# A decoder layer whose inputs are turned and permuted by the host, with a new order of units

### What is the reference?

```python
x = layernorm(x + attn(x))             # causal, with biases bq, bk, bv, bo
x = layernorm(x + xattn(x, ctx, mask)) # mask: key j is masked for token i where True
x = layernorm(x + ffn(x))
# attn:  q, k, v = x @ W + b; softmax over q k^T / 4, causal; (probs @ v) @ Wo + bo
# xattn: Q = x @ w_q.T, K = ctx @ w_k.T, V = ctx @ w_v.T; out @ w_o.T
# ffn:   bitlinear(silu(bitlinear(x, w_gate)) * bitlinear(x, w_up), w_down)
def weight_quant(w):
    scale = 1.0 / clip(mean(abs(w)), 1e-05)
    return clip(round(w * scale), -1.0, 1.0) / scale
def act_quant(x):
    scale = 127.0 / clip(max(abs(x), axis=-1), 1e-05)
    return clip(round(x * scale), -128.0, 127.0) / scale
def bitlinear(x, w):
    return einsum('bsi,oi->bso', act_quant(x), weight_quant(w))
```

### Which lines change?

The host passes x also turned, ctx, the mask and all cross and feed-forward weights turned, and the columns of Wq, Wk and their biases in the order of the stacks. They are loaded to where their turned copies stood. The units that turned them, ScalarE's copies out of PSUM, and VectorE's rearranging copies of the weights are gone. The next x is loaded over xT once its readers are done. The cast of the ternary weights to bfloat16 was done by ScalarE in the copy from PSUM and is now done by GpSimd from SBUF. ORDER is a new string (only its first line is shown).

```diff
 ORDER = (
-    "r01r6sr5r01sr6sr5r6sgw3r5w6m01gm23m45r6m01gw3gm45m01r6fm23w5m01m23w6fm01m45r3w2fm01a45w6r3m01a45fffacm23m01a"
+    "r0sr1sr2sr3r4r5gsr6m01m23r4m56m01ggm23m45gm01r6m23m45m01r6m23a45m01xm23a01m56awa34a12aa56a34m01am56fsom23oa0"
...
-    def crossing():
-        return [Unit("xwT", 0, n, "act") for n in range(4)] + [Unit("maskT", 0, 0, "act")]
-
     def weights():
         units = [Unit("abs", 0, n) for n in range(3)] + [Unit("wsum", 0, 0, "dve")]
-        for n in range(2):
-            units += [Unit("tern", 0, n)] + [Unit("wT", 0, (n, d, f), "act") for d in range(CC) for f in range(FH)]
-        units += [Unit("tern", 0, 2)] + [Unit("wdT", 0, (o, f), "act") for o in range(CC) for f in range(FH)]
-        return units
+        return units + [Unit("tern", 0, n) for n in range(3)]
     def context(b):
-        return ([Unit("ctxT", b, 0, "act")] + [Unit("k2", b, e, "dve") for e in range(CC)]
-                + [Unit("v2", b, 0, "dve")])
+        return [Unit("k2", b, e, "dve") for e in range(CC)] + [Unit("v2", b, 0, "dve")]
...
-    first = [Unit("xT", 0, (0, 0), "act")] + [Unit("kq", 0, 0, "act")]
-    for n in range(1, NP):
+    first = []
+    for n in range(NP):
         first += [Unit("kq", 0, n, "act")]
-        first += [Unit("xT", 0, (0, 1), "act")] if n == 1 else []
         first += [Unit("v", 0, t, "dve") for t in tiles(n - SLOTS + 1)[::2]] if n in (SLOTS - 1, SLOTS) else []
-    chains = {"a": [], "o": [], "m": [], "r": first, "s": [Unit("split", 0, n) for n in range(NP)], "p": [], "w": crossing() + context(0) + weights(),
+    chains = {"a": [], "o": [], "m": [], "r": first, "s": [Unit("split", 0, n) for n in range(NP)], "p": [], "w": [Unit("maskT", 0, 0)] + context(0) + weights(),
               "g": [Unit("move", 0, i) for i in moves],
               "f": [Unit("ffn_load", 0, (n, i)) for n in range(3) for i in range(QUARTERS)], "x": [], "e": [], "b": [], "c": [], "t": [], "u": [], "v": []}
     for b in range(NB):
         chains["b"] += [Unit("bias", b, c) for c in range(QC)]
         chains["t"] += [Unit("store", b, r) for r in range(len(parts(b)))]
         if b:
-            chains["r"] += [Unit("xT", b, (0, h), "act") for h in range(QC)]
...
-            sp.dma_start(y[:, 0:TH, :], x_v[0, :, 0:TH, :]).then_inc(first_loaded[0], 16)
-            sp.dma_start(xw[1][:], Wk.rearrange("(c p) n -> p c n", p=P)).then_inc(kq_loaded[1], 16)
-            sp.dma_start(xw[0][:], Wq.rearrange("(c p) n -> p c n", p=P)).then_inc(kq_loaded[0], 16)
-            sp.dma_start(y[:, TH:TB, :], x_v[0, :, TH:TB, :]).then_inc(first_loaded[1], 16)
-            load_bias(sp, bq_c, bq, bias_loaded[0])
+            sp.dma_start(xT[:, 0], xT_v[0, 0]).then_inc(first_loaded[0], 16)
+            sp.dma_start(wq[:], Wq.rearrange("(c p) n -> p c n", p=P)).then_inc(kq_loaded[0], 16)
+            sp.dma_start(xT[:, 1], xT_v[0, 1]).then_inc(first_loaded[1], 16)
             sp.dma_start(wv[:], Wv.rearrange("(c p) n -> p c n", p=P)).then_inc(v_loaded, 16)
             sp.dma_start(bv_b[:], bv.partition_broadcast(P)).then_inc(v_loaded, 16)
-            for dst, src in zip(xraw[0:2], (Xq, Xk)):
-                sp.dma_start(dst.rearrange("p (c n) -> p c n", c=CC),
-                             src.rearrange("(c p) n -> p c n", p=P)).then_inc(xw_loaded[0], 16)
             for r in range(2):
-                sp.dma_start(ctx_t[r * TK:(r + 1) * TK, :], ctx[0]).then_inc(ctx_loaded, 16)
-            sp.dma_start(mask_raw.rearrange("p (t k) -> p t k", k=TK),
-                         mask[0, 0].rearrange("(t p) k -> p t k", p=P)).then_inc(mask_loaded, 16)
+                sp.dma_start(ctxT[:, :, r * TK:(r + 1) * TK], ctxT_v[0]).then_inc(ctx_loaded, 16)
+            for dst, src in zip(xw, (Xq, Xk, Xv, Xo)):
+                sp.dma_start(dst[:], src.rearrange("(c p) n -> p c n", p=P)).then_inc(xw_loaded, 16)
+            sp.dma_start(mask_raw, mask_turned).then_inc(mask_loaded, 16)
...
-            sp.wait_ge(unit_ready, find["xT", 0, (0, QC - 1)].ready)
-            for dst, src in zip(xraw[2:4], (Xv, Xo)):
-                sp.dma_start(dst.rearrange("p (c n) -> p c n", c=CC),
-                             src.rearrange("(c p) n -> p c n", p=P)).then_inc(xw_loaded[1], 16)
...
-                    if half(u.b, u.idx) > QC:
-                        before = (u.b, 0) if u.idx else (u.b - 1, 1)
-                        sp.wait_ge(unit_ready, find["xT", before[0], (0, before[1])].ready)
-                    sp.dma_start(x_next[:], x_v[u.b, :, u.idx * TH:(u.idx + 1) * TH, :]).then_inc(x_loaded, 16)
+                    h = u.idx
+                    readers = [find["kq", u.b - 1, n] for n in range(NP) if pieces[n][2] == h] + [find["v", u.b - 1, t] for t in tiles(h)[::2]]
+                    sp.wait_ge(unit_ready, max(v.ready for v in readers))
+                    sp.dma_start(xT[:, h], xT_v[u.b, h]).then_inc(x_loaded[h], 16)
...
+                if u.kind == "tern":
+                    n = u.idx
+                    pool.wait_ge(tern_ready, n + 1)
+                    pool.tensor_scalar((gateT, upT, downT)[n][:].rearrange("p c n -> p (c n)"), raw[n], -ROUND, 1.0, ALU.add, ALU.mult
+                                       ).then_inc(tern_cast, 1)
...
-                if kind == "xT":
-                    h = u.idx[1]
-                    if b == 0:
-                        if h == 0:
-                            stir(u, 13)
-                        pe.wait_ge(first_loaded[h], 16)
-                        mm = turn(u, [y[:, t, d * P:(d + 1) * P] for d in range(CC) for t in tiles(h)])
-                    else:
-                        pe.wait_ge(x_loaded, 16 * ((b - 1) * QC + h + 1))
-                        mm = turn(u, [x_next[:, i, d * P:(d + 1) * P] for d in range(CC) for i in range(TH)])
-                elif kind == "kq":
+                if kind == "kq":
                     t, e, h = pieces[u.idx]
                     if b == 0 and u.idx == 0:
-                        stir(u, 12)
-                    if b == 0 and u.idx < 2:
-                        pe.wait_ge(columns_ready, u.idx + 1)
-                    pe.wait_ge(act_taken, find["xT", b, (0, h)].taken)
+                        stir(u, 16)
+                    if b == 0:
+                        pe.wait_ge(kq_loaded[1 - t], 16)
+                        pe.wait_ge(first_loaded[h], 16)
+                    else:
+                        pe.wait_ge(x_loaded[h], 16 * b)
                     for d in range(CC):
...
-                elif kind == "xwT":
-                    pe.wait_ge(xw_loaded[u.idx // 2], 32)
-                    src = xraw[u.idx].rearrange("p (c n) -> p c n", c=CC)
-                    for d in range(CC):
-                        for e in range(CC):
-                            at = d * C + e * P
-                            mm = pe.transpose(ps[:, k, at:at + P], src[:, e, d * P:(d + 1) * P], ident[:])
-                elif kind == "maskT":
-                    pe.wait_ge(mask_ready, 1)
-                    pe.wait_ge(consts_ready, 1)
-                    for rows in four:
-                        for t in range(TB):
-                            mm = pe.transpose(bank_h(k)[rows, t * P:(t + 1) * P], mask_h[:, t * TK:(t + 1) * TK], ident_h[:])
...
-                elif kind == "wT":
-                    n, d, f = u.idx
-                    pe.wait_ge(tern_ready, n + 1)
-                    src = raw[n].rearrange("p (f d) -> p f d", f=FC)
-                    mm = turn_whole(u, [src[:, f * TH + i, d * P:(d + 1) * P] for i in range(TH)])
-                elif kind == "wdT":
-                    o, f = u.idx
-                    pe.wait_ge(tern_ready, 3)
-                    src = raw[2].rearrange("p (o f) -> p o f", o=CC)
-                    mm = turn_whole(u, [src[:, o, (f * TH + i) * P:(f * TH + i + 1) * P] for i in range(TH)])
-                elif kind == "ctxT":
+                elif kind == "k2":
                     pe.wait_ge(ctx_loaded, 32 * (b + 1))
-                    for d in range(CC):
-                        mm = pe.transpose(ps[:, k, d * P:(d + 1) * P], ctx_t[:, d * P:(d + 1) * P], ident[:])
-                elif kind == "k2":
-                    pe.wait_ge(act_taken, find["ctxT", b, 0].taken)
+                    if b == 0:
+                        pe.wait_ge(xw_loaded, 64)
...
+                    if b == 0:
+                        pe.wait_ge(tern_cast, 1 if kind == "gate" else 2)
...
-                elif kind == "ctxT":
-                    ins = act.activation(ctxT[:].rearrange("p d k -> p (d k)"), ps[:, k, 0:CC * P], ACT.Copy)
-                elif kind == "xwT":
-                    ins = act.activation(xw[u.idx][:].rearrange("p d e -> p (d e)"), ps[:, k, :], ACT.Copy)
-                elif kind == "maskT":
-                    for dst, rows in ((maskT[four[0], :], four[0]), (q_mask[four[0], 1, :], four[0]), (q_mask[four[1], 0, :], four[1])):
-                        ins = act.activation(dst, bank_h(k)[rows, :], ACT.Copy)
```

(145 more changed lines are left out.)

46 lines of the change are left out of this document (5 added, 41 removed).

### Where does the old version spend its time?

How to read it: one execution, slowest core, us unless ns; L and a number is a source line. 1 busy time by engine, 2 the same in 40 slices (tenths; PEclk the granted TensorE clock), 3 DMA queues, 4 the chain that set the end, 5 groups by cost and what they waited for, 6 DMA issues and landing times.

```text
span 890.5 us, 22275 instructions
## 1 busy us (share of the span) xinstructions
PE 831.7 (93%) x8451; PEld 395.1 (44%) x8451; DVE 676.6 (76%) x1185; ACT 603.3 (68%) x790; POOL 381.8 (43%) x618
## 2 busy tenths in 40 slices
PE   7989999899999999999999999999999999998875
PEld 4633345344554434534454343543535443445533
DVE  5988798558877699877897679774798857836588
ACT  3477876357875588565776569756596559964485
POOL 5632264554343355533443644552523413353244
PEclk9999999999999999999999999999999999999999
DMA  6643124210320211130221012120120100010001
GB/s 166 178 143 89 38 58 123 71 38 13 97 73 5 57 37 35 45 84 1 73 61 49 24 28 59 43 66 18 45 67 1 49 2 2 2 49 1 2 1 49
DMA packets 51176, 45.46 MB, mean 51 GB/s; under 512 B 11138, under 2 KB 49794, under 8 KB 51074
## 3 DMA queue, kind: packets, MB, share of 16 engines
q1 hardware_dynamic: 47298, 39.31, 16.2%
q0 software_dynamic: 1536, 3.15, 1.5%
q10 hardware_dynamic: 2240, 1.58, 0.7%
HBM read 14.49 MB, written 4.19 MB: 21 GB/s over the span
## 4 chain that ended last, share of the span: by engine, by line
PE 81%; DVE 8%; ACT 6%; issue 3%; POOL 1%; ACTq 1%; POOLq 0%; DVEq 0%
PE ps L1051 16%; PE ps L1036 14%; PE ps L824 10%; PE ps L1010 8%; PE ps L849 6%; PE ps L984 5%; PE ps L916 3%; DVE shift L1385 3%; ACT probs L1173 3%; PE ps L994 3%; PE ps L813 2%; PE ps L945 2%; PE ps L799 2%; PE ps L940 2%; PE ps L957 2%
## 5 line engine op out<-in xcount | busy, mean ns | idle before, releaser
L1173 ACT ACTIVATE probs<-ps 128x1024 f32<-128x1024 f32 (+3 forms) x384 | 297.5, 810 | 127.9 <-PE ps L1036 125.0
L1385 DVE TENSOR_REDUCE shift<-ps 128x2 f32<-128x1024 f32 (+2 forms) x224 | 250.0, 1145 | 52.9 <-PE ps L1010 27.1
L1036 PE MATMUL ps<-q_stack,k_stack 64*128 64x512 bf16 (+3 forms) x1536 | 179.3, 326 | 9.8 <-ACT probs L1173 4.1
L708 POOL TENSOR_SCALAR_AFFINE_SELECT probs<-probs 128x512 f32<-128x512 f32 x128 | 81.1, 638 | 213.3 <-ACT probs L1173 212.7
L1051 PE MATMUL ps<-probs,v_aug 128*32 128x512 f32 (+3 forms) x1536 | 159.3, 499 | 0.4 <-POOL probs L708 0.3
L1010 PE MATMUL ps<-k_stack,q_stack 64*128 64x512 bf16 (+3 forms) x768 | 119.0, 327 | 10.5 <-ACT probs L1173 4.7
L1385 DVE TENSOR_REDUCE shift_h<-ps 128x4 bf16<-128x512 f32 (+2 forms) x96 | 98.1, 1046 | 20.1 <-PE ps L1017 19.6
L1036 PEld LDWEIGHTS ps<-q_stack,k_stack 64*128 64x128 bf16 x1536 | 54.1, 94 | 113.2 <-issue 36.7
L1010 PEld LDWEIGHTS ps<-k_stack,q_stack 64*128 64x128 bf16 x768 | 39.4, 93 | 109.1 <-ACT probs L1173 37.8
L1298 DVE TENSOR_REDUCE shift<-ps 128x8 bf16<-128x512 f32 x64 | 40.6, 685 | 26.7 <-PE ps L926 26.5
L1051 PEld LDWEIGHTS ps<-probs,v_aug 128*32 128x32 f32 x1536 | 33.6, 108 | 48.7 <-issue 37.3
(11 more groups left out here) (209 smaller groups left out, 1441.7 us busy)
## 6 DMA issues: line engine op xcount, KB each, us to landing
q_stack<-part_sb SPq DMA_DIRECT2D x168, 64.0 KB, 2.1
k_stack<-part_sb SPq DMA_DIRECT2D x144, 64.0 KB, 2.0
xt<-in_x SPq DMA_DIRECT2D x8, 512.0 KB, 3.9
out_x<-xt SPq DMA_DIRECT2D x7, 512.0 KB, 3.0
k_stack<-part_sb POOLq DMA_DIRECT2D x48, 64.0 KB, 2.3
x_next<-in_x SPq DMA_DIRECT2D x6, 512.0 KB, 4.3
q_stack<-shiftT SPq DMA_DIRECT2D x128, 1.0 KB
q_stack<-part_sb ACTq DMA_DIRECT2D x24, 64.0 KB, 2.8
```

The source lines that it names most:

```text
L708: pool.affine_select(out=blk, in_=blk, compare_op=ALU.is_ge, fill=0.0, base=0, pattern=[[0, HG], [1, P]], channel_multiplier=-1).then_inc( ...
L1036: mm = pe.matmul(ps[:, u.banks[i], 0:BANK - off], k_stack[rows, part, h, kb * P:(kb + 1) * P], q_stack[rows, part, c, h, off:BANK], start= ...
L1173: act.activation(probs_of(b, n)[:, 2 * p:2 * p + 2, :], pair(u)[:, :, 0:BANK - off], ACT.Exp).then_inc(probs_ready, 1)
L1385: dve.tensor_reduce(to[:, :, pairs[0]:pairs[-1] + 1, qb % TH], pair(u)[:, :, 0:len(pairs) * w].rearrange("p j (h w) -> p j h w", w=w), AX. ...
```

### How long did it take before?

| What | Value |
|---|---|
| time, median of 3 | 892.59 us |
| span of the profiled execution | 890.5 us |
| TensorE busy (matmul) | 831.7 us, 93% |
| VectorE busy | 676.6 us, 76% |
| ScalarE busy | 603.3 us, 68% |
| GpSimd busy | 381.8 us, 43% |
| chain that ended last, TensorE's share | 81% |
| mean granted TensorE clock | 0.994 |

### What was predicted before the run?

TensorE was taken to bound the kernel where most of the change acts. Removed turns (17.5 to 20 us) plus the start (3 to 4) gave about 22 us off 892.6, or 870; less 2 us of gain, 872 us, range 863 to 882.

### Did it help?

New time over old: 0.9693, so faster.

The changed kernel took 864.75 us (median of 4 runs, 863.47 to 865.28) against 892.93 us for the kernel before on the same chip: a ratio of 0.9693, 95% interval 0.9675 to 0.9711. That is 28 us off.

The account below looks back on a forecast made before the run.

Parts of the forecast that it names:

- what is taken from TensorE shortens the end nearly one for one: 250 to 450 us: TensorE, busy 192.91 of 200 us, sets the end, so work removed there comes off nearly in full.
- the new order may regain or lose a few microseconds: TensorE's idle time: the new order might change it by a few microseconds either way, not sizable from the rows.
- The forecast's slower case: Whole kernel: the new order adds about 30 us to TensorE's roughly 59 us of idle, giving 900 us; chance of slower 0.03.
- TensorE's removed work: Turns of x, y, weights, context and mask taken off TensorE: together 17.5 to 20 us.
- The 1.0 of the forecast: TensorE throughout: the share of its removed time expected to come off the end, stated as nearly one for one.
- The start: First product on keys, at 9.85 us before: without the copy of w_k and turn of x, 3 to 4 us gained.
- most weight turns lie in the first 100 us: First 100 us: most weight turns were placed there, where VectorE is as full as TensorE (18.48 of 20 us, 40 to 60).
- VectorE would take back some of the gain: First 100 us: with VectorE as full as TensorE, some gain returns as other waits; 2 us taken off.

### Why the range held the time, and why most of the reasoning did not

The main cause of the measured 28 us is the new order of the units, run on the smaller set of units. With all turns, copies and rearranging removed but the old order kept, the kernel took 889.5 us, 3 us less than before; with the new order 864.75 us, 25 us less again. The forecast was 872 us with a range of 863 to 882; the time lies in it, but the sum behind it did not describe what happened.

- The step that failed: what is taken from TensorE shortens the end nearly one for one, because TensorE is busy 193 of 200 us. With the old order kept, 100 turns put back on TensorE alone at their old places (16 us of it) made the kernel 1.5 us longer, 889.5 to 891.0 us, hardly clear of noise (in the traces the last exponential came 4.4 us later). The busy share had hidden that others were nearly as long at those places: with the turns gone, the chain of waits from 100 to 120 us went over to VectorE's row maxima (57.9% of it), and TensorE's idle time ahead of the score products of both passes grew from 20.3 to 27.9 us (the new order brought it back to 20.1). Between the first and the last exponential the removal of some 13 us of turns bought 0.9 us. By the Trainium skill's page Perfetto Trace Analysis, section Identifying the Most-Contended Engine, matmul busy share is not a good measure of how close a kernel is to its roofline, because pipelined matmuls look smaller in the trace. No run here measured that distance, but busy time is seen not to be work: the same 8,226 matmuls were busy for 820.2 us under the old order (in the run with half of 16 row maxima left out) and for 813.2 us under the new one.
- The step that was mis-sized: the new order may regain or lose a few microseconds. It brought 25 us. The rows could not size it, but it should have had the widest term in the sum. The forecast's slower case, an order that adds some 30 us of idle to TensorE, did not come in the changed kernel. The new order with the turns inserted by hand is an order of that kind: TensorE idled 30 us more than before, and the kernel took 929.3 us.
- TensorE's removed work was sized rightly, 17.5 to 20 us against 18.6 us of busy time in the removed groups. Under the new order a part of such work does count: 72 turns, added with nothing else, cost 8.6 us ahead of the first batch's row maxima (11.7 us of TensorE) and 5.8 us in the later batches (9.1 us of TensorE), shares of 0.7 and 0.6. The 1.0 of the forecast was too much even there.
- The start was right: the first product came 3.8 us earlier (6.07 against 9.85 us), and under the new order putting VectorE's rearranging copies back cost 4.3 us. Under the old order the first exponential came 3.5 us earlier, and that lead is nearly all that the removal brought there.
- That most weight turns lie in the first 100 us was wrong: the trace of before has them from 86 to 139 us, 14 of 48 in the first 100. It did not change the sum much, since 2 us were taken off for it.
- That VectorE would take back some of the gain was right in kind. It is not alone: with 8.5 us of its row maxima left out as well, the kernel with the old order gained only some 2.6 us (886.9 us, not clear of noise), and ScalarE and GpSimd led the chain from 100 to 120 us. In the kernel before the same cut did nothing (891.9 against 892.45 us).

That the forecast was near is luck, an offset of two errors: about 18 us too much for the removed work and the start (some 21 forecast, 3 measured), 25 us too little for the order. The shares depend on which part is taken first. Under the new order the turns would cost some 12 to 14 us again by the shares above and the late start 4.3, which leaves 10 to 12 us of the 28 to the order by itself (an estimate: 18.6 us at 0.64 to 0.73). It was not tried whether an order fitted to the full set of units would gain as much; the hand-made mixture doesn't tell.

What property of the new order brings the 25 us stays open. The traces show that it does not come in one place. The lead of the new order over the old one, both without the units, is 5.4 us at the first of the 384 exponentials, 5.6 at the 96th, 15.1 at the 192nd, 18.1 at the 288th, 23.6 at the last and 25.7 at the end of the span. Since the units stand in another order, one such mark can lead or lag by itself: the first block of the output is stored 4.6 us later in the changed kernel (262.0 against 257.4 us). In the strings, the units of scores and maxima used three pairs of PSUM banks in the old order for 696 of the 704 units that name a pair (01, 23, 45), and use six overlapping pairs in the new one (01, 56, 34, 23, 45, 12, between 189 and 49 times each). That this is the cause was not tried.

### What carries over to other kernels?

In a kernel whose engines all follow one fixed interleaving, try the order and the set of units together: here taking units out brought 3 us under the old order, and 28 us with a new one, more than the work removed. Before pricing removed work by an engine's busy share, look at the chain of waits of that stretch and ask which engine is next: from 40 to 150 us of the kernel before three engines were busy 101, 95 and 85 of 110 us, and removing work from one bought little. To price it by a run, put the work back exactly where it stood; less of the same work a few units away cost 8.8 us in place of 1.5.

### What did the runs show that was not expected?

- 72 unused turns of 128x128 float32 on TensorE (11.5 us) cost 8.8 us ahead of row maxima under the old order, while 100 of them (16 us) at the old places of the turns cost 1.5 us.
- Under the old order without the turns, TensorE's granted clock from 40 to 150 us was 0.97 of full speed (between the levels of 1.2 and 2.4 GHz), against 1.00 before. Less work is not the reason by itself: with turns back at the old places it was 0.98, and the changed kernel, with TensorE busy 16.84 of 20 us from 40 to 60 us (16.52 under the old order), stayed at 1.00. The 0.03 of 110 us are up to some 3 us (an estimate). What lowers the clock here stays open.
- The cast of 128x2048 float32 to bfloat16 on GpSimd took 1.90 us each, three in all. They were added to the engine with the most room; no run prices them alone, and none shows a cost.
